# A two-layer graph network: layer 0's loads and message stores from another queue, its subtractions on another engine

### What does this kernel compute?

```python
h = jnp.maximum(_layernorm(x), 0.0)                       # x: 100000 x 16, 50000 edges, dst sorted
# layer 0
We  = (silu(edge_attr_8 @ W1 + b1) @ W2 + b2).reshape(-1, 16, 16)
msg = einsum('ei,eio->eo', h[src], We)                    # mean over dst
out = segment_sum(msg, dst) / maximum(cnt, 1) + h @ root + bias
x   = x + silu(_layernorm(out) * ln_w + ln_b + h)
# layer 1
h   = jnp.maximum(_layernorm(x), 0.0)
e1  = (edge_attr_16 @ W_msg + b_msg).reshape(E, 16, 16) * h[src][:, :, None]
e2  = (edge_attr_16 @ W_attn + b_attn).reshape(E, 16, 16) * h[src][:, :, None]
ex  = exp(e2 - segment_max(e2, dst)[dst])
x   = x + segment_sum(e1 * ex / segment_sum(ex, dst)[dst], dst).sum(axis=1)
```

### Which lines change?

- Layer 0: ScalarE instead of SyncE issues the loads of edges, pairs, sources and splits, and the message stores, at the head of a chunk (the first few loads stay on SyncE). SyncE keeps the stores to `agg_tab`.
- Layer 0: the two subtractions of `split` go from VectorE to GpSimd, between gathers.
- Layer 1: ScalarE's copy to `asum` moves from behind the exponential to the head of the slot.
- The border stage: two of the four loads of `row_tab`, all but the last group, are issued in slot 188 into buffers of their own; VectorE's preparatory work stands ahead of its wait; each half's difference is signalled by itself, and a block of the result is added after each half.

```diff
+        def keep_msg(eng, i, q, b):
+            c = 4 * i + 2 * q + b
+            eng.wait_ge(l0_msg, c + 1)
+            eng.dma_start(msg_tab[...], msg[b]).then_inc(l0_kept[b], 16)
...
         @block.sync
-            def chunk(i, q, b, last=False):
-                if b == 1: load_src(p[0], p[1])
-                if b == 0:
-                    load_pair(p[0], p[1])
-                    if not first: load_split(i, q)
-                load_edges(*a)
-                if not first:
-                    for part in range(3):
-                        put(*before(i, q, b), part)
-                keep_msg(i, q, b)
+            def chunk(i, q, b):
+                if not (isinstance(i, int) and 4 * i + 2 * q + b == 0):
+                    for part in range(3):
+                        put(*before(i, q, b), part)
...
         @block.gpsimd
+            def split(i, q, k):
+                g, cols = 2 * i + q, split_cols(i, q)
+                pool.wait_ge(sp_p, 3 * g + k + 1)
+                pool.tensor_tensor(spr[:, 0:cols], (spx if k == 0 else spr)[:, 0:cols], spb[q][:, k, 0:cols], ALU.subtract
+                                   ).then_inc(sp_r, 1)
             def gather(i, q):
+                if not (isinstance(i, int) and 2 * i + q < 3):
+                    split(*((i - 1, 0) if q else (i - 2, 1)), 1)
                 for b in range(n):
+                    if b == n - 1 and not (isinstance(i, int) and 2 * i + q < 2):
+                        split(i - 1, q, 0)
                     for t in range(CT):
                         pool.indirect_dma_start(...)
...
         @block.scalar
                     act.wait_ge(l0_hx, g + 1)
+                    keep_msg(act, *((i, q, 0) if b else (i, 0, 1) if q else (i - 1, 1, 1)))
+                load_edges(act, *a)
+                ...  load_pair(act, p[0], p[1]); load_split(act, i, q)   # even chunk
+                ...  load_src(act, p[0], p[1])                           # odd chunk
                 act.wait_ge(l0_ht, c + 1)
...
             def slot(i, k):
+                if valid(i, k - 6):
+                    act.wait_ge(l1_F, n + 1)
+                    nc.scalar.activation(asum[q], bank[6][0:P, :], ACT.Copy).then_inc(l1_ac, 1)
                 if valid(i, k - 2):   # MT copy
                 if valid(i, k - 4):   # Ln, Exp
-                if valid(i, k - 6):
-                    nc.scalar.activation(asum[q], bank[6][0:P, :], ACT.Copy).then_inc(l1_ac, 1)
...
         @block.vector
-                    split(i, q, 0)
...
-                ins = V.tensor_tensor(bm_w[:, h, :], bm_m[:, h, :], bm_x[:, h, :], ALU.subtract)
-            ins.then_inc(b_d, 1)
-            add_x1(0)
-            add_x1(1)
+                V.tensor_tensor(bm_w[:, h, :], bm_m[:, h, :], bm_x[:, h, :], ALU.subtract).then_inc(b_d, 1)
+                add_x1(h)
```

More of the change, by code:

```diff
@@ L51 @@
 STEPS = NCH * 4
+EARLY = 2
+ASIDE = 8 * (STEPS // 8 - 1) + 4
 class Chain:
@@ L241, in gnn_kernel @@
         fts = [carve(P, CT * C).rearrange("p (t c) -> p t c", t=CT) for _ in range(2)]
-        top1, place[0] = place[0] - 2 * CT * C, base1
-        rows4 = [carve(EP, EG * W).rearrange("p (g w) -> p g w", g=EG) for _ in range(4)]
+        top1 = place[0] - 2 * CT * C
+        rows4 = [carve(EP, EG * W).rearrange("p (g w) -> p g w", g=EG) for _ in range(EARLY)]
+        place[0] = base1
+        rows4 += [carve(EP, EG * W).rearrange("p (g w) -> p g w", g=EG) for _ in range(4 - EARLY)]
         place[0] = base1 + 10 * ENDS
@@ L256, in gnn_kernel @@
         assert place[0] <= base1 + 10 * ENDS
-        assert 4 * EG * W <= 10 * ENDS
+        assert (4 - EARLY) * EG * W <= 10 * ENDS
         psum = ctx.enter_context(nc.psum_tensor("psum", [128, 8 * 512], F32))
@@ L380, in gnn_kernel @@
         b_in = sem("b_in")
+        b_early = sem("b_early")
         b_row = sem("b_row")
@@ L463, in chunks_of, with load_pair, load_src @@
             return 1 if isinstance(i, int) and 2 * i + q == PAIRS - 1 else 2
+        def load_pair(eng, i, q):
+            g = 2 * i + q
+            if later(i, g - 1):
+                eng.wait_ge(l0_hx, g - 1)
+            n = chunks_of(i, q)
+            for b in range(n):
+                eng.dma_start(xin[q][:, b, CT:, :].rearrange("p (j t) c -> p j (t c)", j=2),
+                             x_blk[:, bass.ds(4 * g + 2 * b, 2), :]).then_inc(l0_x[q], 16)
+        def load_src(eng, i, q):
+            g = 2 * i + q
+            if later(i, g - 1):
+                eng.wait_ge(l0_c, g - 1)
+            eng.dma_start(src0[q], src_cols[:, bass.ds(2 * g * CT, 2 * CT)]).then_inc(l0_src[q], 16)
@@ new lines, in load_edges, with load_split @@
+        def load_edges(eng, i, q, b):
+            c = 4 * i + 2 * q + b
+            if later(i, c - 1):
+                eng.wait_ge(l0_z, c - 1)
+            eng.dma_start(ea8[b][0:K8, :], ea8T[:, bass.ds(c * CE, CE)]).then_inc(l0_in[b], 16)
+        def load_split(eng, i, q):
+            g, cols = 2 * i + q, split_cols(i, q)
+            if later(i, g):
+                eng.wait_ge(sp_r, 2 * g - 1)
+            eng.dma_start(spx[:, 0:cols], ea16T.rearrange("c (b n) -> (c b) n", b=8)[:, bass.ds(g * SPLITC, cols)]
+                         ).then_inc(sp_in, 16)
@@ L465, in _, with after @@
+        def keep_msg(eng, i, q, b):
+            c = 4 * i + 2 * q + b
+            eng.wait_ge(l0_msg, c + 1)
+            eng.dma_start(msg_tab[bass.ds(c * CT, CT), :, :].rearrange("t p c -> p t c"), msg[b]
+                         ).then_inc(l0_kept[b], 16)
+        def after(i, q, b, n):
+            k = 2 * q + b + n
+            return i + k // 4, k // 2 % 2, k % 2
         @block.sync
         def _(sp):
[L467 to L497, removed]
             def put(i, q, b, part):
@@ L506, in put @@
                                  ).then_inc(l0_put[b], 16)
[L508 to L513, removed]
             def before(i, q, b):
                 return (i, q, b - 1) if b else (i, 0, 1) if q else (i - 1, 1, 1)
-            def after(i, q, b, n):
-                k = 2 * q + b + n
-                return i + k // 4, k // 2 % 2, k % 2
-            def chunk(i, q, b, last=False):
[L525 to L530, removed]
-                if b == 0:
-                    p = after(i, q, 0, 4)
-                    if full or 2 * p[0] + p[1] < PAIRS:
-                        load_pair(p[0], p[1])
-                    if not first:
-                        load_split(i, q)
-                a = after(i, q, b, 2)
-                if full or 4 * a[0] + 2 * a[1] + a[2] < NCH:
-                    load_edges(*a)
-                if not first:
+            def chunk(i, q, b):
+                if not (isinstance(i, int) and 4 * i + 2 * q + b == 0):
                     for part in range(3):
                         put(*before(i, q, b), part)
-                keep_msg(i, q, b)
-            load_src(0, 0)
+            load_src(sp, 0, 0)
             sp.wait_ge(s_rows, 1)
-            load_pair(0, 0)
-            load_edges(0, 0, 0)
+            load_pair(sp, 0, 0)
+            load_edges(sp, 0, 0, 0)
             for dst_ap, src_ap in (
@@ L560, in _ @@
                 sp.dma_start(dst_ap, src_ap).then_inc(s_dload, 16)
-            load_edges(0, 0, 1)
-            load_src(0, 1)
-            load_pair(0, 1)
+            load_edges(sp, 0, 0, 1)
+            load_src(sp, 0, 1)
+            load_pair(sp, 0, 1)
             for dst_ap, src_ap in (
@@ L568, in _ @@
                 sp.dma_start(dst_ap, src_ap).then_inc(s_small, 16)
-            load_split(0, 0)
+            load_split(sp, 0, 0)
             sp.wait_ge(s_zero, 1)
@@ L574, in _ @@
             sp.dma_start(msg_tab[T:T + 1, :, :].rearrange("a p c -> (a p) c"), zero[:, 0:C]).then_inc(s_zeroed_row, 16)
-            load_src(1, 0)
-            chunk(0, 0, 0)
             sp.wait_ge(s_row, 1)
@@ L654, in rows_of, with ends_of @@
                 return row_tab[m, bass.ds(16 * i + 2 * k, 2), :, :].rearrange("t q w -> q t w")
+            def ends_of(m, lo_, hi_):
+                return row_tab[m, :, :, :].rearrange("t q w -> (t q) w").rearrange("(g p) w -> p g w", p=EP)[:, lo_:hi_, :]
             def slot(i, k):
+                if isinstance(i, int) and 8 * i + k == ASIDE:
+                    for q in range(2):
+                        sp.wait_ge(l1_rowd[q], 16 * (ASIDE - 2))
+                    for m in range(min(EARLY, 2)):
+                        sp.dma_start(rows4[m][:, 0:EG - 1, :], ends_of(m, 0, EG - 1)).then_inc(b_early, 16)
+                    if EARLY > 2:
+                        for q in range(2):
+                            sp.wait_ge(l1_rowl[q], 8 * (ASIDE - 4))
+                        sp.dma_start(rows4[2][:, 0:EG - 1, :], ends_of(2, 0, EG - 1)).then_inc(b_early, 16)
                 if valid(i, k - 6):
@@ L689, in _ @@
             for m in range(4):
-                sp.dma_start(rows4[m], row_tab[m, :, :, :].rearrange("t q w -> (t q) w")
```

(61 more changed lines are left out.)

### Where does the old version spend its time?

The page is one execution under the profiler, slowest core; times in us unless marked ns, Lnnn a source line. Parts: engine busy times, 40 slices in busy tenths (PEclk is TensorE's granted clock), DMA queues, the critical chain, the costliest instruction groups (busy, mean ns, idle before and its releaser), DMA issues.

```text
span 2041.1 us, 39180 instructions
## 1 busy us (share of the span) xinstructions
PE 1545.3 (76%) x7464; PEld 1125.2 (55%) x7464; DVE 1705.2 (84%) x3488; ACT 1326.3 (65%) x3142; POOL 1178.1 (58%) x1196
## 2 busy tenths in 40 slices
PE   4587777777777569648888888888888888888711
PEld 2355454544545365226666666666666666667511
DVE  7888888788879579549999999999999999999752
ACT  1355444454445554139888898998889898989720
POOL 6666666656654000046777777777777777777431
PEclk7799999899899789769999999999999999999955
DMA  6633333333333433422222232222223222222155
GB/s 199 188 77 78 78 78 77 77 69 78 78 77 82 128 101 95 127 72 82 57 60 77 57 82 57 74 65 61 79 58 82 58 77 63 62 78 59 32 160 157
DMA packets 287692, 173.26 MB, mean 85 GB/s; under 512 B 103634, under 2 KB 269424, under 8 KB 287500
## 3 DMA queue, kind: packets, MB, share of 16 engines
q1 hardware_dynamic: 233892, 150.79, 26.0%
q0 software_dynamic: 38240, 9.70, 4.5%
q10 hardware_dynamic: 15466, 11.86, 1.8%
HBM read 104.79 MB, written 68.28 MB: 85 GB/s over the span
## 4 chain that ended last, share of the span: by engine, by line
PE 39%; issue 15%; ACT 15%; SPq 12%; DVE 11%; DMA 7%; POOL 1%; ACTq 1%; DVEq 0%; POOLq 0%
PE psum L1012 10%; PE psum L990 8%; ACT arena L1224 6%; ACT arena L1232 5%; SPq L504 5%; PE psum L970 4%; PE psum L958 4%; PE psum L981 4%; SPq L505 4%; DMA out_dram<-arena 2%; DMA msg_tab<-arena 2%; PE psum L821 2%; DVE arena L1500 1%; PE psum L841 1%; DVE arena L1548 1%
## 5 line engine op out<-in xcount | busy, mean ns | idle before, releaser
L766 POOL DMA_INDIRECT arena<-x_tab,arena x392 | 372.9, 951 | 349.1 <-DMA arena<-in_src_cols_dram 220.2
L735 POOL DMA_INDIRECT arena<-in_x_dram,arena x392 | 403.3, 1029 | 240.2 <-issue 126.0
L776 POOL DMA_INDIRECT ft_tab<-arena x392 | 384.3, 980 | 143.1 <-issue 116.7
L1881 DVE TENSOR_TENSOR arena<-psum,arena 128x512 f32<-128x512 f32 x392 | 268.8, 686 | 63.6 <-PE psum L958 51.8
L1012 PE MATMUL psum<-arena 128*128 128x256 f32 x784 | 217.4, 400 | 121.3 <-ACT arena L1232 121.2
L821 PE MATMUL psum<-w_sb,arena 128*128 128x256 f32 x784 | 217.5, 412 | 70.6 <-DVE arena L1500 67.1
L1906 DVE TENSOR_TENSOR_SCAN arena<-arena,psum 128x256 f32<-128x256 f32 x392 | 246.2, 670 | 0.8 <-PE psum L981 0.8
L1012 PEld LDWEIGHTS psum<-arena 128*128 128x128 f32 x784 | 133.4, 189 | 204.8 <-issue 162.8
L1001 PE MATMUL psum<-arena 128*128 128x256 f32 x784 | 223.1, 387 | 2.3 <-ACT arena L1219 2.3
L990 PE MATMUL psum<-arena 128*128 128x256 f32 x784 | 201.8, 380 | 0.1
L821 PEld LDWEIGHTS psum<-w_sb,arena 128*128 128x128 f32 x784 | 143.9, 199 | 101.9 <-DVE arena L1500 77.4
(11 more groups left out here) (219 smaller groups left out, 3385.6 us busy)
## 6 DMA issues: line engine op xcount, KB each, us to landing
agg_tab<-arena SPq DMA_DIRECT2D x392, 68.0 KB
arena<-flag_tab SPq DMA_DIRECT2D x49, 512.0 KB
arena<-dst_tab SPq DMA_DIRECT2D x49, 512.0 KB
row_tab<-arena SPq DMA_DIRECT2D x784, 4.0 KB
agg_tab<-arena SPq DMA_DIRECT2D x4, 1666.0 KB, 13.1
arena<-agg_tab SPq DMA_DIRECT2D x8, 816.0 KB, 4.9
arena<-in_x_dram SPq DMA_DIRECT2D x50, 128.0 KB, 4.2
arena<-in_x_dram,arena POOLq DMA_INDIRECT x392, 4.4
```

The lines of the kernel that those rows point to most:

```text
L735: pool.indirect_dma_start(out=xin[q][:, b, t, :], out_offset=None, in_=x, in_offset=bass.IndirectOffsetOnAxis(ap=src0[q][:, b * CT + t:b * ...
L766: pool.indirect_dma_start(out=rows1[b][:, t, :], out_offset=None, in_=x1_tab, in_offset=bass.IndirectOffsetOnAxis(ap=src1[b][:, t:t + 1], ...
L776: pool.indirect_dma_start(out=ft_tab, out_offset=bass.IndirectOffsetOnAxis(ap=sc1[b][:, t:t + 1], axis=0), in_=fts[b][:, t, :], in_offset= ...
L1881: V.tensor_tensor(En[k % 8][:, t, :, :].rearrange("p m (o i) -> p m o i", i=C), bank[t][0:P, :].rearrange("p (m o i) -> p m o i", m=2, i=C ...
```

### What were the times without the change?

| what | before |
|---|---|
| time, median of 3 runs | 2042.4 us (2038.2 to 2046.61) |
| profiled execution, its own time | 2043.32 us |
| span of the profile | 2041.1 us |
| VectorE (DVE) busy | 1705.2 us, 84% |
| TensorE (PE) busy | 1545.3 us, 76% |
| ScalarE (ACT) busy | 1326.3 us, 65% |
| GpSimd (POOL) busy | 1178.1 us, 58% |
| DMA, mean | 85 GB/s |

### What happened to the run time?

The edit saved 4.9% of the run time.

The changed kernel takes 1942.0 us (median of 4 runs, 1941.0 to 1943.6) against 2040.3 us before (4 runs beside it): a ratio of 0.9514, 95% interval 0.949 to 0.9539, or 98.3 us less.

The account below looks back on a forecast made before the run. SyncE's queue was taken to bound layer 0, then GpSimd, and a ring layer 1. Gains of 50 us (layer 0), 40 (layer 1) and 8 (end) made 2042 less 98, shaded to 1948 us, between 1905 and 2000.

Parts of the forecast that it names:

- this queue sets the pace: Layer 0: SyncE's queue limits; moving message store and loads to ScalarE takes it from about 25.2 us a pair to some 20.
- a ring sets the slot: Layer 1: last product waits for the copy, logarithm for TensorE, setting 5.3 us a slot; moving the copy cuts this.
- 8 forecast: At the kernel's end: early boundary loads and earlier sums give some 8 us.
- A pair of 25.2 us before, and 2.2 us saved in each of some 23 pairs: Layer 0: a pair of chunks falls from about 25.2 us to about 23, saving 50 us in all.
- the 50 forecast: Layer 0's whole gain: 2.2 us in some 23 pairs, 50 us.
- GpSimd as the next limit, at about 23 us a pair: Layer 0 after the change: sixteen gathers with gaps make 21.3 us, with the two subtractions about 23 us a pair.
- The subtraction was estimated at 0.8 us: Layer 0: each of two subtractions moved to GpSimd costs 0.8 us there, estimated from VectorE's 0.42 us.
- Layer 1 with 40 us: Layer 1's gain from moving the copy: slots go from 5.3 to 5.1 us, over 196 slots 40 us.
- the 5.1 that was forecast: Layer 1's slot after the change: 5.1 us, as VectorE's busy time allows no less than 4.95 us.
- The rival, subtractions at 3 us each: Layer 0 pair takes 27 us, loses 45 us; layer 1 gains only 20; time 2060 us; chance of slower 0.05.

### Why was the prediction right, and which terms were mis-sized?

The forecast was 1948 us, from a sum of 98 us of gains that was shaded a little; 98.3 us were measured, 1942.0 us. Three causes make it up; the first two were undone by themselves:

- **SyncE's queue in layer 0, the main cause.** With the layer-0 loads and message stores put back on SyncE the kernel took 1997.6 us against 1942.0: 55.6 us, of which some 52 in layer 0. The forecast said that this queue sets the pace and that moving transfers to ScalarE's queue relieves it. It is the sum on the queue that counts: with the message stores alone put back the kernel took 1940.3 us, no loss, since the queue's work still fitted into a pair; with the loads alone put back 1969.1 us and 25.0 us a pair; with both, 26.3 us a pair, the length before the change. The Trainium skill says (DMA: Bandwidth & Descriptors, "Issuing engines are not separate DMA queues") that starting transfers on several engines saves only the sequencer's time for starting them, usually small beside the transfer. The first part fits the traces: the DMA engines' mean busy share from 400 to 500 us was 0.34 before and 0.37 after, so the engines behind the queues had room. But here the issue time was the limit: eight stores took 8.70 us to issue.
- **The copy in layer 1.** With ScalarE's copy put back behind the exponential the kernel took 1974.6 us: 32.6 us. The forecast said that a ring sets the slot and that moving the copy to the slot's start cuts it. TensorE's last product of a slot waits for the copy, the copy stands behind the logarithm and the exponential, and the logarithm waits for an earlier product, which TensorE reaches only behind the last product of the slot before. With the copy put back the last product waited 99.1 of 850 us for it, with the change 0.0. The cut let VectorE, at 193.04 of 200 us, run almost without waits.
- **The border stage.** From the last reduction of layer 1 to the end it took 104.2 us before and 93.8 after, 10.4 less against 8 forecast. All six traces with the changed border stage have 93.8 to 95.2 us there, but no run undid it by itself, so which of its parts gave the gain is not shown.

Mis-sized terms:

- *A pair of 25.2 us before, and 2.2 us saved in each of some 23 pairs.* Measured 26.3 before and 23.26 after: 3.0 us, 61 in 20 pairs. The 25.2 us were taken from rows inside one turn of SyncE's loop; twice the 12.82 us between the two message stores read would have been 25.6. Two pairs make a turn, and the turn itself costs the queue some 3 us, which the stretch left out: once the queue was behind, pairs of 24.8 and of 28.8 us alternated, 26.8 in the mean.
- *A cost that was not seen.* The first pairs start 8.2 us later (the row sums at 142.60 instead of 134.38). Ahead of layer 0's second pair ScalarE's queue clears `ft_tab`, and the transfers that it has taken over stand behind that: one message store took 3.97 us to issue and one load of edges 5.26 us, and the copy that TensorE waits for began at 89.47 us instead of 78.63. VectorE then stood still for 8.39 us. The runs bear this out: with the message stores put back on SyncE that copy began at 84.62 and the first pairs started at 137.81, with the loads put back at 81.71 and 134.29. 61 less 8 are the 52 us that layer 0 gained, close to the 50 forecast by luck, because two errors cancel.
- *The middle stage.* It was not in the sum and gave 6.0 us: the gather from the message table now starts 0.9 us before VectorE's last running sum starts; before, it started 7.1 us after. With the message stores put back on SyncE the stage took 198.3 us instead of 193.9, against 199.9 before the change.
- *GpSimd as the next limit, at about 23 us a pair.* The pair takes 23.26 us and VectorE waits for gathers, so the number holds. The sense of a lone limit does not: with the subtractions back on VectorE, GpSimd was freed of two times 0.68 us a pair and the kernel still took 1948.7 us, 23.79 us a pair: GpSimd then waited 40.8 us of 470 for VectorE, and VectorE 31.5 us for ScalarE. Both stand right behind. The subtraction was estimated at 0.8 us and took 0.684, against 0.415 on VectorE. The Trainium skill gives a ratio of 1.96 for an addition of 2048 elements (GPSIMD Engine Reference, "Elementwise — side-by-side cycle accounting"); at the 256 elements here the trace has the smaller ratio, 1.65.
- *Layer 1 with 40 us.* It gave 33.6. The slot after, 5.09 us, is the 5.1 that was forecast; the slot before was 5.28 rather than 5.3 in the steady part. That the sum of 98 us met the measured gain is in part luck as well: layer 1 gave 6.4 us less than its term, and the middle stage, which had none, 6.0.

The rival, subtractions at 3 us each that slow GpSimd's gathers, did not come about: a subtraction took 0.68 us, and the mean gather went from 1.03 to 1.07 us.

### What carries over to other kernels?

A queue that only issues transfers has a capacity, like an engine: add up its issue times with the look-ups between them and the turn of its loop, and set the sum beside the period that the engines need. In this kernel a transfer moved away from the queue paid while the sum lay above that period, and paid nothing below it: a pair took 26.30 us with loads and message stores on SyncE, 25.01 without the message stores and 23.26 without either, where GpSimd sets the pace; with the message stores alone on it, 23.38. In the kernel's time, putting back the loads alone cost 27 us, the message stores alone nothing, both 56. When work is moved onto another in-order queue, look at what that queue holds in the prologue too: here the loads and message stores landed behind a large clear, and the first pairs started 8 us later.

### What did the runs show that was not expected?

The turn of SyncE's loop, in the kernel before (chain of waits: start, us, what):

```profile
428.81 0.38 SPq L512
...
429.36 2.66 issue
432.02 0.06 SPq L581
...
432.32 0.41 SPq L474
```

Between a chunk's last transfer and the first of the next turn 2.66 us pass in which the queue waits for nothing that the profile shows; L581 is the loop itself. Inside a turn the same step, from a message store to the next load, is 0.2 us (404.34 to 404.54). It comes once in two pairs and cost the full queue more than any one of its loads; with the loads alone put back on SyncE, 2.96 us pass at the same place (412.74 to 415.70). What fills it is not shown.

ScalarE's queue behind the clear of `ft_tab`, in the changed kernel (timeline), and last the same copy in the kernel before, which waited for TensorE:

```profile
69.09 7.68 ACTq L448 DMA_DIRECT2D ft_tab<-arena  x4
76.87 3.97 ACTq L506 DMA_DIRECT2D msg_tab<-arena  x1
80.88 5.26 ACTq L492 DMA_DIRECT2D arena<-in_ea8T_dram  x1
86.18 2.17 ACTq L477 DMA_DIRECT2D arena<-in_x_dram  x2
...
89.47 0.38 ACT L1130 ACTIVATE arena<-psum 128x256 f32<-128x256 f32 x1 [25.29 <-issue]
...
78.63 0.38 ACT L1090 ACTIVATE arena<-psum 128x256 f32<-128x256 f32 x1 [17.17 <-PE psum L864]
```

A message store that takes 0.41 us to issue at 415.87 takes 3.97 right behind the clear, and a load of edges 5.26 instead of 0.31. The two loads of `x` that follow take 2.17 us, against 0.94 later. Why the issue of these transfers takes longer there is not shown.
